# Nine late tables built by VectorE in the attention loop instead of by GpSimd, and an exchange of rows and images moved from loads to stores

**Profile.** How to read it: one execution, slowest core, us unless ns; L and a number is a source line. 1 busy time by engine, 2 the same in 40 slices (tenths; PEclk the granted TensorE clock), 3 DMA queues, 4 the chain that set the end, 5 groups by cost and what they waited for, 6 DMA issues and landing times.

```text
span 436.6 us, 11187 instructions; the slowest of 8 cores (426.9 to 436.6 us)
## 1 busy us (share of the span) xinstructions
PE 322.6 (74%) x4714; PEld 201.3 (46%) x4714; DVE 325.9 (75%) x672; ACT 159.5 (37%) x488; POOL 81.2 (19%) x89
## 2 busy tenths in 40 slices
PE   1588564527667777787679996995399979998776
PEld 0564232314234443454335773453266655776553
DVE  2779578626489998668689769967764767998895
ACT  3763111102212212221207435653145321756864
POOL 1000000000000004998019000039500000300005
PEclk9999699988888999999989999999589997999989
DMA  8999999999999999999950277002011041000004
GB/s 246 326 331 334 344 338 339 333 319 350 347 341 333 345 344 326 329 338 342 339 190 3 97 185 107 3 27 76 0 52 51 15 135 48 3 2 0 1 26 168
DMA packets 22274, 85.51 MB, mean 196 GB/s; under 512 B 1680, under 2 KB 10000, under 8 KB 13904
## 3 DMA queue, kind: packets, MB, share of 16 engines
q1 hardware_dynamic: 21136, 80.25, 55.9%
q10 hardware_dynamic: 1088, 4.54, 3.0%
HBM read 78.50 MB, written 6.29 MB: 194 GB/s over the span
## 4 chain that ended last, share of the span: by engine, by line
PE 49%; DVE 24%; issue 16%; ACT 6%; DMA 5%; SPq 0%; DVEq 0%; ACTq 0%
PE banks L525 13%; PE banks L502 7%; PE banks L928 4%; PE banks L1365 3%; DVE mixed L676 3%; DMA bulk<-in_w 3%; PE banks L992 2%; ACT bulk L612 2%; DMA xs<-in_x 2%; DVE bulk L1994 2%; PE banks L492 2%; DVE twin L673 2%; PE banks L426 2%; PE banks L324 2%; PE banks L433 2%
## 5 line engine op out<-in xcount | busy, mean ns | idle before, releaser
L525 PE MATMUL banks<-bulk 128*32 128x256 f32 x1040 | 76.7, 411 | 61.3 <-issue 30.5
L307 POOL TENSOR_TENSOR bulk<-coef,cst 128x256 f32<-128x256 f32 (+1 forms) x60 | 68.5, 1187 | 242.0 <-DVE coef L800 168.6
L612 ACT COPY bulk<-banks 64x128 f32<-64x128 f32 x130 | 35.3, 272 | 143.8 <-PE banks L502 143.0
L673 DVE TENSOR_TENSOR twin<-banks,cst 128x512 f32<-128x512 f32 x64 | 44.1, 690 | 50.7 <-PE banks L525 50.3
L525 PEld LDWEIGHTS banks<-bulk 128*32 128x32 f32 x1040 | 32.6, 113 | 90.9 <-issue 42.4
L676 DVE TENSOR_REDUCE mixed<-twin 128x64 f32<-128x512 f32 x64 | 66.7, 1042 | 2.2
L502 PE MATMUL banks<-cst,bulk 128*64 128x128 f32 x520 | 45.7, 299 | 1.0 <-DVE bulk L362 1.0
L502 PEld LDWEIGHTS banks<-cst,bulk 128*64 128x64 f32 x520 | 29.2, 144 | 29.8 <-issue 25.7
L935 ACT COPY bulk<-banks 128x512 f32<-128x512 f32 x45 | 25.1, 591 | 26.6 <-PE banks L928 26.6
L928 PE MATMUL banks<-bulk 32*32 32x256 f32 x1056 | 30.0, 413 | 3.8 <-ACT bulk L935 1.4
L935 DVE COPY bulk<-banks 128x512 f32<-128x512 f32 x21 | 14.5, 691 | 16.7 <-PE banks L928 16.6
(11 more groups left out here) (346 smaller groups left out, 529.6 us busy)
## 6 DMA issues: line engine op xcount, KB each, us to landing
bulk<-in_w SPq DMA_DIRECT2D x64, 1024.0 KB, 14.6
xs<-in_x SPq DMA_DIRECT2D x4, 512.0 KB, 8.0
g_d<-mixed ACTq DMA_DIRECT2D x4, 512.0 KB, 3.6
mixed<-g_d SPq DMA_DIRECT2D x4, 512.0 KB, 8.6
mix_d<-twin SPq DMA_DIRECT2D x8, 256.0 KB, 2.8
mixed<-mix_d SPq DMA_DIRECT2D x4, 512.0 KB, 4.2
out<-bulk SPq DMA_DIRECT2D x8, 256.0 KB, 2.1
bulk<-in_vp ACTq DMA_DIRECT2D x1, 1120.0 KB, 13.2
```

Source lines behind the costliest of these rows:

```text
L307: last = nc.gpsimd.tensor_tensor(table_of(f).rearrange("p (m k) -> p m k", k=KQ)[:, at:at + n], coef[:, f * 2 * NH + at:f * 2 * NH + at + ...
L525: last = nc.tensor.matmul(bank[32 * q:32 * q + 32, b * KY * T:(b + 1) * KY * T], operands[:, at:at + 4 * KY], weights_of(j)[:, k * KY * T: ...
L612: last = nc.scalar.copy(x_tiles[rows, j % XTILES, :, f, :], spec_bank(j)[rows, 0:2 * PAIRS].rearrange("p (m a) -> p m a", a=2))
L673: tt(t.rearrange("p (s k o) -> p s k o", s=SETS, k=KY), ps[4 + j % 4].rearrange("p (s k o) -> p s k o", s=SETS, k=KY), K("own_ky").unsquee ...
```

**Timings so far.**

| what | before |
|---|---|
| time, median of 3 runs | 438.79 us |
| the profiled execution's own time | 438.44 us |
| its span on the slowest core (cores: 426.9 to 436.6) | 436.6 us |
| PE, DVE, ACT, POOL busy | 322.6, 325.9, 159.5, 81.2 us |
| attention loop, steps m = 0 to 6 | from about 288 to 352 us |
| DVE line 1745, 8 calls | 15.0 us in all, the longest 12.97, those of its size elsewhere 0.29 |
| granted clock 284 to 300.6 us; 300.6 to 313; 313 to 316.5; 316.5 to 326 | 1.00; 0.63; 0.50; 0.86 |
| ScalarE's four normalising activations | from 244.0 to about 252.2 us |
| SyncE's issues of the four loads of `g_d` | from 255.98 us, 5.01 us in all |

**Task.**

```python
def _L1_conv_ref(x, ...):
    xa = x.reshape(B * T, 1, H, W)
    xn = _inorm(xa, norm1_w, norm1_b)
    k = _fno_layer(xn, Kcw, Ksw, Hs, Ws)
    q = _fno_layer(xn, Qcw, Qsw, Hs, Ws)
    v = _fno_layer(xn, Vcw, Vsw, H, W)
    ...
    scores = jnp.einsum('bntk,bnsk->bnts', qf, kf) / (np.float32(np.sqrt(Hs * Ws)) * temperature)
    p_attn = jax.nn.softmax(scores, axis=-1)
    av = jnp.einsum('bnts,bnsk->bntk', p_attn, vf)
    ...
    p = _fno_layer(av, Pcw, Psw, H, W)
    a = _inorm(p + xa, attn_w, attn_b)
    an = _inorm(a, norm2_w, norm2_b)
    m = _fno_layer(an, m0cw, m0sw, H, W, inner_norm=True, act=True)
    m = _fno_layer(m, m1cw, m1sw, H, W, inner_norm=True, act=False)
    out = _inorm(m, mon_w, mon_b) + a
    return out.reshape(B, T, H, W)

x = x + _L0_conv_ref(_gn(x), ...)
x = x + _L1_conv_ref(_gn(x), ...)
```

**Patch.** Tables 24 to 32 are built by VectorE in one operation each: two in every step m = 0 to 3 of the attention loop, one behind the first copy of heads and one behind the third, and the last one in step 4. GpSimd builds none in the loop, and no table is made in four parts any more. The stores of `g_d` are issued by SyncE, sixteen of them (four blocks of 32 image rows for each normalised quarter), and write HBM with the images outermost, in pieces of 128 elements (512 bytes). The loads are four whole ones of 1024 columns on all 128 partitions, each issued once the one before it has landed. One wait of ScalarE for all tables becomes a wait for the first 24.

```diff
@@ -213,7 +213,7 @@
 
 def build(nc, x_d, w_d, consts, cat, pieces, weights, wat, out_d):
     small_d, qk_d, vp_d, low_d = weights
-    g_d = nc.dram_tensor("g_d", (P, T, N), F32).ap()
+    g_d = nc.dram_tensor("g_d", (Q, T, P // Q, N), F32).ap()
     mix_d = nc.dram_tensor("mix_d", (Q, 2, Q, T, 4, N), F32).ap()
     whole = ExitStack()
 
@@ -300,14 +300,11 @@
         def quad(tile, m):
             return tile[:, m * BANK:(m + 1) * BANK]
 
-        def table(f, parts=1):
-
-            n = 2 * NH // parts
-            for at in range(0, 2 * NH, n):
-                last = nc.gpsimd.tensor_tensor(table_of(f).rearrange("p (m k) -> p m k", k=KQ)[:, at:at + n],
-                                               coef[:, f * 2 * NH + at:f * 2 * NH + at + n].unsqueeze(2).broadcast_to([P, n, KQ]),
-                                               K("mask").unsqueeze(1).broadcast_to([P, n, KQ]), ALU.mult)
-            return last
+        def table(eng, f):
+
+            n = 2 * NH
+            return eng.tensor_tensor(table_of(f).rearrange("p (m k) -> p m k", k=KQ), coef[:, f * n:f * n + n].unsqueeze(2).broadcast_to([P, n, KQ]),
+                                     K("mask").unsqueeze(1).broadcast_to([P, n, KQ]), ALU.mult)
 
         def along_both(bank, turned, pq, rows, cols):
 
@@ -465,10 +462,10 @@
                 pool.wait_ge(coef_ready, 1)
                 pool.wait_ge(mixer_in, 16)
                 for f in range(EARLY_TABLES):
-                    table(f).then_inc(diag_ready, 1)
+                    table(nc.gpsimd, f).then_inc(diag_ready, 1)
                 pool.wait_ge(mix_ps, NF + 1)
                 for f in range(EARLY_TABLES, BEHIND_MIX):
-                    table(f).then_inc(diag_ready, 1)
+                    table(nc.gpsimd, f).then_inc(diag_ready, 1)
 
             @block.tensor
             def _(pe):
@@ -938,10 +935,17 @@
             @block.sync
             def _(sp):
 
-                sp.wait_ge(g_saved, 64)
-                for q in range(Q):
-                    sp.dma_start(gn_t[32 * q:32 * q + 32, :].rearrange("t (y w) -> t y w", w=N),
-                                 g_d[32 * q:32 * q + 32, :, :].rearrange("y t w -> t y w")).then_inc(gt_in, 16)
+                for k in range(4):
+                    sp.wait_ge(g_ready, k + 1)
+                    for q in range(Q):
+                        sp.dma_start(g_d[q, 8 * k:8 * k + 8, :, :].rearrange("t y w -> y t w"),
+                                     gn[32 * q:32 * q + 32, k * 1024:(k + 1) * 1024].rearrange("y (t w) -> y t w", w=N)).then_inc(g_saved, 16)
+                sp.wait_ge(g_saved, 16 * 4 * Q)
+                by_image = g_d.rearrange("q t y w -> (q t) (y w)")
+                for k in range(4):
+                    if k >= 1:
+                        sp.wait_ge(gt_in, 16 * k)
+                    sp.dma_start(gn_t[:, k * 1024:(k + 1) * 1024], by_image[:, k * 1024:(k + 1) * 1024]).then_inc(gt_in, 16)
 
             @block.tensor
             def _(pe):
@@ -1019,8 +1023,6 @@
                 def normed(k):
                     c = slice(k * 1024, (k + 1) * 1024)
                     nc.scalar.activation(gn[:, c], xs[:, c], ACT.Identity, bias=shift[:, 0:1], scale=scale[:, 0:1]).then_inc(g_ready, 1)
-                    act.wait_ge(g_ready, k + 1)
-                    act.dma_start(g_d[:, 8 * k:8 * k + 8, :].rearrange("w t y -> w (t y)"), gn[:, c]).then_inc(g_saved, 16)
 
                 act.wait_ge(scaled2, 1)
                 for c in range(2):
@@ -1321,13 +1323,6 @@
 
             @block.gpsimd
             def _(pool):
-                pool.wait_ge(used, NPROD)
-                pool.wait_ge(vec_wide, 1)
-                for f in range(BEHIND_MIX, MF):
-                    if f + 1 >= HSLOTS:
-                        pool.wait_ge(p_ps, (f + 1 - HSLOTS) // 4 + 1)
-                    table(f, 4).then_inc(diag_ready, 1)
-
                 pool.wait_ge(p_ps, QUADS + 1)
                 nc.gpsimd.memset(spec_c[:, NS:], 0.0).then_inc(c_zeroed, 1)
 
@@ -1606,7 +1601,7 @@
                         for f in fs[1:]:
                             copy_heads(act, nc.scalar.copy, f, 0, h_act)
                     if m == 2:
-                        act.wait_ge(diag_ready, MF)
+                        act.wait_ge(diag_ready, BEHIND_MIX)
                         square(0)
                     if m >= 2:
                         square(m - 1)
@@ -1801,6 +1796,15 @@
                 def crosses(lo, hi):
                     add_rows(ysp, x_part, x_rows, lo, hi, cross_done)
 
+                def late_table(n):
+
+                    f = BEHIND_MIX + n
+                    if f >= MF:
+                        return
+                    if f + 1 >= HSLOTS:
+                        dve.wait_ge(p_ps, (f + 1 - HSLOTS) // 4 + 1)
+                    table(nc.vector, f).then_inc(diag_ready, 1)
+                dve.wait_ge(diag_ready, BEHIND_MIX)
                 for m in range(LAST):
                     fs = late_heads(m)
                     copy_flat(m)
@@ -1811,6 +1815,7 @@
                         link(nc.vector.tensor_reduce(xs1[:, :], pix_sums[:, :], AX.X, ALU.add))
                         ts(base_rows[:, 0:T], K("same_img")[:, 0:T], xs1[:, :], None, ALU.mult).then_inc(pix_rows_ready, 1)
                     copy_heads(dve, nc.vector.tensor_copy, fs[0], 1, h_dve)
+                    late_table(2 * m)
                     if m == 1:
                         filter_only([0])
                     if m == 0:
@@ -1818,6 +1823,7 @@
                         nc.vector.tensor_copy(img["mix_const"][:, :], const_bank).then_inc(mix_ready, 1)
                     for f in fs[1:]:
                         copy_heads(dve, nc.vector.tensor_copy, f, 1, h_dve)
+                    late_table(2 * m + 1)
                     if m == 1:
                         cross_only([0])
                     if m == 0:
```

**After the run.** The kernel now needs 1.1% less time.

| | before | after |
|---|---|---|
| first comparison, median (lowest to highest) | 438.96 us (437.55 to 442.13, 4 executions) | 433.44 us (433.33 to 433.57, 4) |
| ratio, 95% interval | | 0.9891 [0.9851, 0.9931] |
| profiled execution: its time, span of the slowest core | 438.44, 436.6 us | 433.33, 431.5 us |
| second comparison, another occasion | 436.13 us (433.21 to 445.57, 21) | 431.61 us (431.25 to 438.33, 12) |
| its ratio, 95% interval | | 0.991 [0.9873, 0.9947] |

A forecast was written before the change was run, and what follows sets the result against it. The prediction took one wait in the attention loop, TensorE's for VectorE's multiply held up by GpSimd, as the bound. Its terms, -12.1 - 1.5 + 3 = -10.6 us, gave 427.8 us, range 424.5 to 431.5 us.

The forecast's parts named there:

- The term of 12.1 us for the pause: Attention loop: TensorE's 12.44 us standstill for VectorE's multiply held up by GpSimd's table work goes, -12.1 us.
- The clock's 1.5 us: Attention loop: the granted clock, down at half for a while behind the pause, stays up, some 1.5 us more gained.
- The 3 us for VectorE's tables: Loop: nine tables of 1.22 us mostly fit in VectorE's waits; 0.4 us per ordinary step, 1.2 the third, +3 us.
- The exchange gives nothing back: Before the first pixel products at 291.50 us: stores and loads end near 282 us, off the path, gaining nothing.
- The way to the other side: Stores issued at 1.25 us, serial loads 8.6 us each: exchange ends near 303 us, kernel takes 441 us; slower 0.02.

**Why the prediction was wrong.**

**Measured, and its cause.** The kernel became 5.5 us faster (438.96 to 433.44 us) and, on another occasion, 4.5 us (436.13 to 431.61); the prediction was 427.8 us, 10.6 us or more faster. The gain has two causes. VectorE is no longer held behind GpSimd on single cores: the kernel before had a core at 436 us or more, at an undiminished clock, in 16 of 46 executions, and those took 441 to 442 us in the median against 434.7 for the others; the change had none in 12. None was held either with VectorE's tables and the old exchange, or with GpSimd's tables in spaced or in whole pieces, in 10 executions each. And the moved exchange takes 2.2 us off the median core (alone: 430.6 to 428.4 us), which is most of the 3.2 us that the change gains on executions without a held core. Moving the tables gives an ordinary core next to nothing: alone 430.6 to 429.9. How much of the first 5.5 us is the one and how much the other is not known, since of the four executions of the kernel before in that comparison only the profiled one has its cores on record.

**The term of 12.1 us for the pause was the step that failed.** The mechanism was read rightly: VectorE's multiply of 12.97 us ended 0.15 us behind GpSimd's last piece, and it went when GpSimd's work went. Its size for the kernel was not: the prediction took 12.1 of the 12.44 us that TensorE stood on one core as a gain of the kernel's time. They came from the page of the slowest core, and in that execution the same multiply took 0.49 to 0.51 us on the seven others, the next of which had a span of 432.3 against 436.6 us. Taking the hold away could lower that execution by 4.3 us and no more, until something else helps all cores. For that one core the sum was near: its first five steps of the loop took 51.3 us and take 41.0 on an ordinary core after the change, 10.3 us less, where 10.6 were forecast. Against the held executions alone, 442.15 us, the change gains 10.5 us, against the others 3.2 us (434.81 to 431.61); a median mixes the two by how often a core was held on that occasion.

**The clock's 1.5 us**, for a clock that would stay up in the loop, hung on the same pause and belonged to the same core. On an ordinary core half clock follows the shorter pause of the third step, behind the sums of column zero, and that pause remains: after the change 32 products of heads behind it still took 1.09 us, where they take 0.70 at full clock, and on the slowest core the granted clock was 0.50 from 314 to 320 us. That core lost as much again at the loop's start: its clock was 0.50 from 290 to 292 us, the first 32 attention sums took 1.78 us, against 1.08 on a core with the clock at 1.00, and the first step 9.02 us in place of 7.52, all behind the same wait of 0.46 us. Such a first step stands on 6 of the 40 cores profiled with the exchange moved and on none of the 24 without; why is open.

**The 3 us for VectorE's tables were too small.** The length of one, 1.22 us, was right. With the tables cut to 16 columns the median core fell by 5.2 us, and steps two to five of the loop by 0.8, 3.1, 0.75 and 0.7 us on the cores compared. The ordinary step was put at 0.4 and the third at 1.2. In the third step the table of the step before pushes the filter, the filter pushes the sums of column zero, and a further table stands between the two copies of heads that TensorE waits for. Against the kernel before they cost an ordinary core little all the same, since GpSimd's tables cost it 5.5 us by making VectorE wait, a gain that the prediction doesn't count.

**"The exchange gives nothing back" missed a gain of 2.2 us.** That the exchange ends off the path was right: the last load was issued by 271.7 us and took about 3.9 us, ahead of the first pixel product at 294.3. But the old scattered loads kept the DMA engines full until about 268.5 us, and TensorE stood for 1.5 to 3.4 us in the middle of the products with no wait shown. With the exchange moved, alone or with the tables, the pause is gone and the stretch from the first product to the turned probabilities takes 24.5 us on every core (24.8 on one), in place of 25.3 to 27.7. That was to be seen before: on the slowest core TensorE stood from 268.66 to 270.91 us, in the stretch in which the loads were landing, and the page has it as 2.2 us of "issue" in front of the sums behind the products:

```profile
L992 PE MATMUL banks<-bulk 128*32 128x256 f32 x144 | 11.1, 387 | 2.3 <-issue 2.2
```

That the pause is a late fetch of instructions is very probable and not shown outright: with the old loads TensorE went on 1.25 to 1.55 us after a packet of the instruction queue had landed, on all 24 cores profiled, and with the exchange moved that packet had landed in time on all 40.

**The way to the other side**, an exchange that ends behind the first pixel product, did not come about: sixteen stores were issued in 9.7 us, 0.6 us each, not 1.25, and serial whole loads landed in 3.9 us, not 8.6.

**What to carry to other kernels.**

A page shows the slowest core of one execution. Before a pause on it is counted as gain, look for the same instruction on the other cores: if it is there only once, removing it brings the time to the next slowest core, and the rest depends on how often it happens. GpSimd work beside VectorE work out of SBUF has a price per operation and now and then a large one; spacing GpSimd's operations with a semaphore removed the large one here for 3 us of GpSimd's own time, and was as fast as giving its work to VectorE, whose own chain was on the path. An "issue" gap on TensorE while many small packets land is worth a look at the form of the transfer.

**What the runs showed of the hardware.**

VectorE operations with all operands in SBUF waited for the GpSimd operation under way: 0.61 for 0.28 us beside pieces of 256 columns, up to 1.94 for 0.26 us beside pieces of 1024; the filter multiply with an operand in PSUM took 0.29 us in all cases. The Trainium skill (SBUF — State Buffer, Who interferes with whom) says that a VectorE instruction with two SBUF inputs contends with a GpSimd instruction that reads SBUF, and that their shared ports are an exclusive lock. On seven of eight cores the trace before agrees, with a wait for no more than the piece under way.

What was not expected is that the one who waits can stay behind again and again: in two profiles one of eight cores had one VectorE operation held for 12.97 and 12.18 us, over some twenty GpSimd pieces of 0.6 us, until the last had ended. It was the same operation both times, the first filter multiply. With gaps of 0.12 us between the pieces of a table no execution of ten had such a core, against 10 of 21 of the kernel before beside it; with pieces four times as long none of ten, against 6 of 25, which chance alone would give in 6 of 100 cases. Why it hits one core and not the next stays open.
